# Attention scores over 64-row tiles with a two-head block diagonal of K, and the attention turns written out without a loop

**Trace summary.** One profiled execution on the slowest core, in us unless ns is written; L12 is line 12 of the kernel. 1 busy time (PEld: TensorE's weight loads), 2 busy tenths in 40 slices (PEclk: granted clock), 3 DMA queues, 4 the chain that ended last, 5 costly groups with the idle time before them and its releaser, 6 DMA issues.

```text
span 2621.9 us, 51987 instructions
## 1 busy us (share of the span) xinstructions
PE 2501.5 (95%) x14656; PEld 1942.4 (74%) x14656; DVE 1653.1 (63%) x3534; ACT 1767.8 (67%) x4485; POOL 1123.1 (43%) x1274
## 2 busy tenths in 40 slices
PE   3999999999999999589999999999999999999999
PEld 2676767676767776467888888888888888888887
DVE  5666656565657754475675576576567567657655
ACT  1676667575757777376776696686677668668666
POOL 3343334343434433044454364454445446445445
PEclk8999999898989999799999999999999999999999
DMA  3222222221212211243132122212213213222321
GB/s 110 60 70 63 70 67 66 67 74 59 74 59 78 66 38 50 101 137 105 42 106 87 50 95 88 76 61 97 84 44 105 86 47 99 85 69 70 95 71 61
DMA packets 99872, 198.77 MB, mean 76 GB/s; under 512 B 10928, under 2 KB 10928, under 8 KB 99568
## 3 DMA queue, kind: packets, MB, share of 16 engines
q1 hardware_dynamic: 94576, 179.29, 21.0%
q0 software_dynamic: 5120, 17.31, 2.5%
HBM read 145.66 MB, written 50.86 MB: 75 GB/s over the span
## 4 chain that ended last, share of the span: by engine, by line
issue 29%; POOL 25%; PE 2%; DVE 1%; ACT 1%; POOLq 1%; DMA 0%; SPq 0%; DVEq 0%; ACTq 0%
POOL t_lo L1215 23%; POOL sh_lo L1215 1%; POOLq L1213 1%; DVE ps_u L1584 0%; DVE f_lo L1609 0%; ACT x L1378 0%; DVE t L1591 0%; DMA x<-h 0%; ACT t_hi L1433 0%; PE ps_g L1230 0%; PE fwork L1230 0%; PE ps_u L1230 0%; PE ps_u L1231 0%; PE ps_g L1231 0%; PE ps_u L1232 0%
## 5 line engine op out<-in xcount | busy, mean ns | idle before, releaser
L1215 POOL TENSOR_TENSOR t_lo<-t,t_hi 128x512 fp32r<-128x512 f32 x512 | 664.9, 1299 | 422.3 <-ACT t_hi L1433 422.3
L410 POOL TENSOR_TENSOR probs<-probs,inv 128x512 f32<-128x512 f32 x256 | 265.8, 1041 | 532.4 <-DVE inv L835 531.4
L1584 DVE TENSOR_TENSOR ps_u<-ps_u,square 128x512 f32<-128x512 f32 x512 | 357.2, 698 | 156.1 <-ACT square L1420 150.1
L654 ACT ACTIVATE probs<-ps_s,nmax 128x128 f32<-128x128 f32 x1024 | 363.3, 379 | 79.2 <-DVE nmax L829 74.9
L1433 ACT ACTIVATE t_hi<-t 128x512 fp32r<-128x512 f32 x512 | 320.5, 626 | 118.9 <-PE ps_y L1232 69.3
L1591 DVE TENSOR_TENSOR t<-ps_u,w_all 128x512 f32<-128x512 f32 x512 | 354.1, 692 | 61.2 <-DMA w_all<-w_rows 22.3
L1416 ACT ACTIVATE square<-ps_g 128x512 f32<-128x512 f32 x544 | 319.8, 588 | 92.2 <-PE ps_g L1232 90.1
L1420 ACT ACTIVATE square<-square 128x512 f32<-128x512 f32 x544 | 344.1, 633 | 17.2
L661 ACT ACTIVATE pT<-ps_t 128x512 f32<-128x512 f32 x256 | 154.0, 602 | 121.8 <-PE ps_t L553 121.0
L654 ACT ACTIVATION_READ_ACCUMULATOR probs<-ps_s,nmax 128x1 f32 x1024 | 224.8, 220 | 0.0
L1230 PE MATMUL ps_y<-t_hi,f_hi 128*128 128x512 f32 x512 | 209.8, 410 | 12.4 <-POOL t_lo L1215 12.2
(11 more groups left out here) (198 smaller groups left out, 5363.2 us busy)
## 6 DMA issues: line engine op xcount, KB each, us to landing
w_all<-w_rows SPq DMA_DIRECT2D x256, 256.0 KB, 3.2
h<-h SPq DMA_DIRECT2D x64, 256.0 KB, 2.1
res<-h SPq DMA_DIRECT2D x64, 256.0 KB, 3.1
h<-res SPq DMA_DIRECT2D x64, 256.0 KB, 2.0
x<-h SPq DMA_DIRECT2D x16, 1024.0 KB, 5.6
fres<-h SPq DMA_DIRECT2D x16, 1024.0 KB, 7.3
out<-fres SPq DMA_DIRECT2D x64, 256.0 KB, 2.1
fres<-in_w_ffn SPq DMA_DIRECT2D x14, 512.0 KB, 3.6
```

What stands on the lines that cost most here:

```text
L410: pool.tensor_tensor(probs[:, s % RING, :, :], probs[:, s % RING, :, :], inv[:, s % RING, :].rearrange("p (h o) -> p h o", o=1).to_broadca ...
L654: e = act.activation(probs[:, s % RING, j, :], ps_s[:, b, x, y, i, :], ACT.Exp, bias=nmax[:, b, x, y, i:i + 1], accum_out=total[:, s % RIN ...
L1215: pool.tensor_tensor(lo, t[:, t_slot(j), :], hi.bitcast(F32), ALU.subtract).then_inc(t_lo_done, 1)
L1584: dve.tensor_tensor(dst, product, square[:, j % 2, :], ALU.mult).then_inc(t1_done, 1)
```

**Old kernel.**

| what | before |
|---|---|
| time, median of 3 runs | 2624.29 us (2623.11 to 2624.45) |
| the profiled execution's own time | 2623.72 us |
| its span in the profile | 2621.9 us |
| granted TensorE clock, mean of the span | 0.972 |
| TensorE busy (matmul) | 2501.5 us, 95% |
| TensorE weight loads | 1942.4 us, 74% |
| ScalarE busy | 1767.8 us, 67% |
| VectorE busy | 1653.1 us, 63% |
| GpSimd busy | 1123.1 us, 43% |

**Reference program.**

```python
h = base_weight[x] + lora_A.T[x] @ lora_B.T
x = layernorm(h)
cq  = layernorm(x @ W_dq)  * q_ln_g  + q_ln_b      # 512 -> 128
ckv = layernorm(x @ W_dkv) * kv_ln_g + kv_ln_b     # 512 -> 128
Q, K, V = cq @ W_uq, *split(ckv @ W_ukv)           # 16 heads of 32 each
scores = einsum('bhqd,bhkd->bhqk', q, k) / sqrt(32)
attn = softmax(where(causal, scores, -inf))
h = h + (einsum('bhqk,bhkd->bhqd', attn, v) merged) @ W_o.T
h = h + ffn(layernorm(h))                          # 16 experts, top 8, and a shared one
```

**Patch.**

- Scores. Before, each head is a product over its own 32 rows, into 128 columns: in a pair of slots eight products, in two rounds (y = 0, 1) with the mask between them, and the second round waits for the first. Afterwards K is kept as block diagonals of two heads (`k_diag`): 64 rows of Q against 64 rows of a matrix of 256 columns, in which each head's 32 rows stand in its own 128 columns and the rest is zero. A pair of slots takes the mask first and then four products.
- Copies of K. A bank with K was copied whole by one instruction of ScalarE; now each of its four heads is copied by itself into its block, the first K_ON_DVE[i] of them by VectorE and the others by ScalarE, and each of the two engines frees half of the bank. `k_diag` is zeroed once by GpSimd, after the weights that are staged in it have been split.
- The order. MIDWAY, END, the lags and the lists of who copies what are new: three of seven copies of Q, V and the embedding's transposes leave VectorE for ScalarE.
- The loop. On every engine all 19 turns are written out; the loop is gone.

```diff
@@ -96,44 +96,42 @@
 ROW_TILES = HPC // ROW_HEADS
 ROWS = P // ROW_TILES
-INV_LAG, NORM_LAG = 1, 2
-T_LAG, C_LAG = 3, 3
+INV_LAG, NORM_LAG = 1, 1
+T_LAG, C_LAG = 3, 2
 RING = 8
-PV_LAGS = (6, 5, 6, 5)
-TURN_FIRST, COPY_FIRST = False, True
-MIDWAY = {0: (("art", 0),), 2: (("art", 1), ("k", 1), ("q", 1)), 3: (("h", 1), ("h", 2)),
-          4: (("k", 2), ("v", 1)), 5: (("v", 0), ("v", 2)), 7: (("q", 3),), 8: (("k", 3), ("xt", 0)),
-          9: (("out", 1),), 14: (("wd", 0), ("k", 0)), 15: (("out", 3),)}
-END = {0: (("q", 2), ("h", 0)), 3: (("h", 3),), 5: (("v", 3),), 6: (("out", 0),), 9: (("ct", 0), ("ct", 1)),
-       10: (("xt", 1), ("out", 2)), 11: (("xt", 2),), 12: (("xt", 3),), 15: (("q", 0), ("wd", 1))}
+PV_LAGS = (6, 5, 4, 4)
+TURN_FIRST, COPY_FIRST = True, False
+MIDWAY = {0: (("art", 0), ("art", 1)), 2: (("q", 1),), 3: (("v", 1),), 4: (("v", 3),), 5: (("v", 0),),
+          6: (("k", 2),), 7: (("q", 3), ("k", 3)), 8: (("out", 0),), 9: (("ct", 0), ("ct", 1)),
+          10: (("out", 1), ("k", 0)), 11: (("xt", 0),), 12: (("out", 2), ("xt", 1)),
+          13: (("out", 3), ("xt", 2)), 14: (("wd", 0), ("xt", 3)), 15: (("wd", 1), ("q", 0))}
+END = {0: (("k", 1), ("q", 2)), 2: (("h", 0), ("h", 1)), 3: (("h", 2),), 4: (("v", 2),), 5: (("h", 3),)}
 FRONT = ("art", "h", "xt", "wd")
-STATS_AT, NORM_AT, C_NORM_AT, SPLIT_AT = (3, 5), 7, 4, 13
+STATS_AT, NORM_AT, C_NORM_AT, SPLIT_AT = (3, 6), 10, 5, 14
 C_SEED_AT = 2
-O_HI_AT = {0: 2, 5: 3, 9: 0, 13: 1}
-O_LO_AT = {0: 2, 5: 3, 9: 0, 13: 1}
-GATHER_AT, RSTD_AT, C_RSTD_AT = 7, 6, 3
-INVERT_FIRST = (6, 7, 11, 13, 14)
-ON_DVE = (("art", 1), ("q", 0), ("q", 2), ("q", 3), ("v", 0), ("v", 2), ("v", 3))
+O_HI_AT = {0: 2, 4: 3, 7: 0, 12: 1}
+O_LO_AT = {2: 2, 5: 3, 10: 0, 13: 1}
+GATHER_AT, RSTD_AT, C_RSTD_AT = 8, 7, 3
+INVERT_FIRST = (0, 7, 9, 10, 11, 15)
+ON_DVE = (("art", 0), ("q", 2), ("v", 2), ("v", 3))
+K_ON_DVE = (1, 3, 2, 2)
 DRAINS = 2
-ACT_AHEAD = (("art", 0), ("k", 0), ("k", 1), ("k", 2), ("k", 3), ("q", 1), ("v", 1), ("wd", 0))
-DVE_AHEAD = (("art", 1), ("h", 1), ("h", 2), ("k", 0), ("k", 2), ("out", 1), ("out", 3), ("v", 0), ("v", 2))
+ACT_AHEAD = (("art", 1), ("ct", 0), ("ct", 1), ("k", 0), ("k", 2), ("k", 3), ("q", 0), ("q", 1), ("q", 3), ("v", 1), ("wd", 0), ("wd", 1), ("xt", 1), ("xt", 2))
+DVE_AHEAD = (("art", 0), ("k", 3), ("out", 3))
 ACT_BEHIND = ()
-DVE_BEHIND = (("h", 0), ("out", 2), ("xt", 1), ("xt", 2))
-PAIRS = (GROUPS - 4) // 2
+DVE_BEHIND = ()
 def is_turn(n, which):
...
@@ -232,21 +230,19 @@
         qT = sb("qT", [P, DC, TOK], F32)
 
 
+        k_diag = sb("k_diag", [P, DC, TILES, ROW_HEADS, P], F32)
+        raw = [k_diag[:, :, :, :, :].rearrange("p a b c d -> p (a b c d)")[:, cols] for cols in W_PIECES[:2]]
+        raw.append(res[:, :, :].rearrange("p t k -> p (t k)"))
         v = sb("v", [P, TILES, D], F32)
         probs = sb("probs", [P, RING, HPC, P], F32)
-        nmax = sb("nmax", [P, 2, ROW_TILES, ROW_HEADS, 2], F32)
+        nmax = sb("nmax", [P, 2, ROW_TILES, 2, ROW_HEADS], F32)
         total = sb("total", [P, RING, HPC], F32)
         inv = sb("inv", [P, RING, HPC], F32)
         pT = sb("pT", [P, 4, HPC * P], F32)
         oT_hi = sb("oT_hi", [P, 2, DC, TOK], F32R)
         oT_lo = sb("oT_lo", [P, 2, DC, TOK], F32R)
 
-        kT = sb("kT", [P, DC, TOK], F32)
-        raw = [kT[:, :, :].rearrange("p m k -> p (m k)")[:, 0:W_UQ],
-               probs[:, 0:4, :, :].rearrange("p s j k -> p (s j k)")[:, 0:W_O - W_UQ],
-               res[:, :, :].rearrange("p t k -> p (t k)")]
-
-        ps_s = pb("ps_s", [P, 2, ROW_TILES, ROW_HEADS, 2, P], F32)
+        ps_s = pb("ps_s", [P, 2, ROW_TILES, 2, ROW_HEADS, P], F32)
         ps_t = pb("ps_t", [P, HPC * P], F32)
         ps_o = pb("ps_o", [P, TOK], F32)
         work = pb("work", [P, 2, 512], F32)
...
@@ -421,6 +412,9 @@
                             drained(pool, n, "h", TILES - 1)
                             pick(n + 3)
                         gather(n + 3, step - GATHER_AT)
+                        if is_turn(n, -2) and step == GATHER_AT:
+                            pool.wait_ge(w_lo_done, len(W_PIECES))
+                            pool.memset(k_diag[:, :, :, :, :], 0.0).then_inc(k_zeroed, 1)
                     if step == RSTD_AT and has_part(n, "h", 0):
                         newton_of(2 * NEWTON_OPS * (n + 2), TILES)
                     if step == C_RSTD_AT and has_part(n, "ct", 0):
...
@@ -528,22 +517,15 @@
                     drained(pe, n - (m == 0), "k", m)
                 at_least(pe, exp_done, SLOTS * n + s - 2)
                 banks = ps_s[:, (s // 2) % 2]
-                for y in range(ROW_HEADS):
-                    if y == 1:
-                        pe.wait_ge(rows_free, SLOTS * n + s + 2)
-                    for i in range(2):
-                        for x in range(ROW_TILES):
-                            head = ROW_HEADS * x + y
-                            rows = slice(head * DH, (head + 1) * DH)
-                            mm = pe.matmul(banks[:, x, y, i, :], qT[rows, m, (t + i) * P:(t + i + 1) * P],
-                                           kT[rows, m, (t + i) * P:(t + i + 1) * P],
-                                           start=(y == 0 and i == 0), stop=(y > 0), skip_group_check=True)
-                            if y == 0 and i == 1:
-                                mm.then_inc(rows_free, 1)
-                    if y == 0:
-                        for x in range(ROW_TILES):
-                            pe.matmul(banks[:, x, :, :, :], ident_b[:, :], mask[:, :, :], start=False, stop=False,
-                                      skip_group_check=True)
+                for x in range(ROW_TILES):
+                    pe.matmul(banks[:, x, :, :, :], ident_b[:, :], mask[:, :, :], start=True, stop=False,
+                              skip_group_check=True)
+                for i in range(2):
+                    for x in range(ROW_TILES):
+                        rows = slice(x * ROWS, (x + 1) * ROWS)
+                        mm = pe.matmul(banks[:, x, i, :, :], qT[rows, m, (t + i) * P:(t + i + 1) * P],
+                                       k_diag[rows, m, t + i, :, :], start=False, stop=True,
+                                       skip_group_check=True)
                 mm.then_inc(scores_full, 2)
 
             def probs_turn(n, s):
...
@@ -604,12 +586,7 @@
                     work_on(n, side, END.get(step, ()))
 
             pe.wait_ge(ident_conv, 2)
-            for n in (-2, -1, 0):
-                turn(n, n % 2)
-            with pe.Fori(0, PAIRS) as k:
-                turn(2 * k + 1, 1)
-                turn(2 * k + 2, 0)
-            for n in range(2 * PAIRS + 1, GROUPS + 1):
+            for n in range(-2, GROUPS + 1):
                 turn(n, n % 2)
 
         @block.scalar
...
@@ -641,7 +618,13 @@
                          n, "q", i)
 
             def k_copy(n, i):
-                was_read(act.activation(kT[:, i, :], bank_of(n, "k", i), ACT.Copy), n, "k", i)
+                if is_turn(n, -1):
+                    act.wait_ge(k_zeroed, 1)
+                for j in range(K_ON_DVE[i], HPC):
+                    op = act.activation(k_diag[j * DH:(j + 1) * DH, i, :, j % ROW_HEADS, :],
+                                        bank_of(n, "k", i)[j * DH:(j + 1) * DH, :].rearrange("p (t k) -> p t k", t=TILES),
+                                        ACT.Copy)
+                was_read(op, n, "k", i, 1)
 
             def v_copy(n, t):
                 was_read(act.activation(v[:, t, :], bank_of(n, "v", t), ACT.Copy), n, "v", t)
...
@@ -650,9 +633,9 @@
                 act.wait_ge(max_done, SLOTS * n + s // 2 * 2 + 2)
                 at_least(act, pT_full, SLOTS * n + s - RING + 1)
                 for j in range(HPC):
-                    b, x, y, i = (s // 2) % 2, j // ROW_HEADS, j % ROW_HEADS, s % 2
-                    e = act.activation(probs[:, s % RING, j, :], ps_s[:, b, x, y, i, :], ACT.Exp,
-                                       bias=nmax[:, b, x, y, i:i + 1], accum_out=total[:, s % RING, j:j + 1])
+                    b, x, i, y = (s // 2) % 2, j // ROW_HEADS, s % 2, j % ROW_HEADS
+                    e = act.activation(probs[:, s % RING, j, :], ps_s[:, b, x, i, y, :], ACT.Exp,
+                                       bias=nmax[:, b, x, i, y:y + 1], accum_out=total[:, s % RING, j:j + 1])
                 e.then_inc(exp_done, 1)
 
             def pT_copy(n, s):
...
@@ -815,7 +793,13 @@
                                          bank_of(n, "art", j)[0:3 * RANK, 0:2 * P]), n, "art", j)
 
             def k_copy(n, i):
-                was_read(dve.tensor_copy(kT[:, i, :], bank_of(n, "k", i)), n, "k", i)
+                full(dve, n, "k", i)
+                if is_turn(n, -1):
+                    dve.wait_ge(k_zeroed, 1)
+                for j in range(K_ON_DVE[i]):
+                    op = dve.tensor_copy(k_diag[j * DH:(j + 1) * DH, i, :, j % ROW_HEADS, :],
```

(21 more changed lines are left out.)

**Estimate beforehand.** The prediction took TensorE time in the attention stage to bound the kernel. From 2624 us it took 34 for scores and 55 for loop edges and added 8 for waits: about 2543 us, range 2500 to 2598.

**Effect.** New time over old: 0.975, so faster.

The changed kernel took 2557.8 us (median of 4 runs, 2556.8 to 2559.4) against 2623.7 us before (4 runs, 2622.7 to 2624.5): a ratio of 0.975, 95% interval 0.9733 to 0.9766, or 66 us less.

The account below looks back on a forecast made before the run.

Parts of the forecast that it names:

- 34 us for the scores: Attention scores: eight records of 256 columns replace sixteen of 128, saving 0.2 to 0.3 us per pair, 27 to 41 us.
- 55 us for the loop edges: Five backward jumps of the attention loop: writing the turns out removes issue stops and low clock, about 55 us.
- 8 us against it for longer waits: Attention: twelve more K copies a turn fit, but work banks are held longer; 5 to 10 us lost.
- TensorE sets the pace: Attention stage: TensorE time counts, busy 61.16 of 62.30 us a turn, unless ScalarE or VectorE begins to hold it.
- the turn of 62.3 us: Attention: taken as a turn without a loop edge, with TensorE busy 61.16, ScalarE 43.23 and VectorE 41.02 of 62.30 us.
- 20 us of stops: Five backward jumps: TensorE waits for nothing but issue, 14.6 + 5.1 = 20 us, which should go.
- 35 us of lost clock: Turns behind the five jumps: mean clock 0.86 costs about 9 us each, 7 counted as lost; 35 us.
- the rival of the forecast: Attention: 1.2 us waits for four longer-held K banks, low clock; 168 us lost against 89 gained, about 2703 us; slower 0.08.

**Why the prediction missed its size.**

The forecast was 2543 us, from 34 us for the scores, 55 us for the loop edges and 8 us against it for longer waits. The direction held and the time, 2557.8 us, lay in the range, but one term was far too small. That TensorE sets the pace held, though the turn of 62.3 us that the forecast read as clear of edges has 1.1 us of a stop at its end, and a clear one took 59.3; no term hangs on that.

**The main cause of the gain is the end of the loss at the loop edges.** The kernel before with its turns written out and nothing else changed took 2572.2 us against 2625.5: 53.3 us of the gain. The forecast added 20 us of stops and 35 us of lost clock, 55 us. The 35 counted 7 of some 9 us a jump as lost, without a reason given; that it came out (53.3 less 20 is 33) is in part luck. At each of the five backward jumps TensorE had stood for 2.3 to 3.3 us and then again for 0.4 to 1.5 us. The granted clock was 0.50 (1.2 GHz) for 17.1 us there, from 510.1 to 527.2 us at one of them, and fell ahead of the second stop each time. Written out, the clock was 1.00 (2.4 GHz) in all of these turns and every turn took 59.2 to 59.5 us. The page "Runtime: NRT & Kernel Launch" of the Trainium skill, section "Instruction fetch mechanics", says that a taken branch to a place outside the fetched window makes an engine wait until the code has come; the trace agrees with a stop at every backward jump, which went when the jumps went, but it shows no record of the fetch itself.

**The scores came in at the low end of their range.** The forecast was 27 to 41 us, and 34 in the sum. With the old order, the turns written out and each K bank still copied by one instruction (which leaves the odd heads' columns zero, at the same work for TensorE), the new scores took the kernel from 2572.2 to 2544.3 us: 27.8 us. A record of 256 columns took 133 ns beside 80 ns for one of 128, so eight took 1.06 us in place of 1.28 for sixteen, at the slow end of the 0.96 to 1.07 us that were forecast.

**The step that failed is the price of the K copies.** It had been seen that twelve more copies a turn fit the engines' busy time, and 5 to 10 us of waits were taken for it, 8 in the sum. In the changed kernel, copying each K bank whole again took 19.5 us off (2538.3 us), so the copies by head cost more than twice the term. The total load is not too high (ScalarE is busy 45.5 and VectorE 44.0 of 58.6 us); it is the place that costs: with the copies by head, VectorE normalises 1.1 us later in the turn, and TensorE stands 0.8 us in each turn for `xn`, the normalised rows; with whole copies that wait is 0.1 us. That is 0.7 of the 1.1 us by which a turn grew; the rest is spread over smaller delays and was not placed. A copy of 32 partitions took 589 ns on ScalarE, one of 128 took 597, so splitting a copy by heads multiplies its price. The page "TensorEngine Tiling (Array Packing)" of the Trainium skill, section "PSUM Bottleneck", warns that tiling speeds up TensorE and not the copies out of PSUM, which may then set the pace. These waits agree in part: the copies themselves had grown here, and with whole copies the shorter scores paid.

**The new order was taken for a small matter, and it is what lets the new scores pay where K is copied by head.** Where K is copied whole it brings 6 us (2538.3 us against 2544.3 with the old order), at the edge of the noise, as the 95% intervals of the two ratios to the kernel before overlap; the turns themselves are no shorter (57.4 and 57.2 us), so what gain there is lies ahead of them and behind. Where K is copied by head, the old order took 2616.4 us and the new one takes 2557.8. In the old order (in its slowest run, 2630.0 us) TensorE stood 4.2 us a turn for banks that VectorE held, longest 2.3 us, and the mean clock fell to 0.97. That is the rival of the forecast, longer-held banks and a lower clock: it was real, and the order, which gives three of VectorE's other copies to ScalarE and moves the banks apart, is what keeps it from happening. In the old order the copies cost 72 us (2616.4 less the 2544.3 with whole copies), where the rival had put 168.

The terms measured one after the other: 2625.5, less 53.3 for the loop, less 27.8 for the scores, less 6.0 for the order, plus 19.5 for the copies, is 2557.9 us. Each is the difference of one kernel to the next, so the sum has to close; it sizes the terms along this one way. Beside the forecast's sum the copies are 11.5 us dearer, the scores give 6.2 and the loop 1.7 less, and the order, which had no term of its own, gives 6.0 more: 13.4 of the 14.8 us missed. The other 1.4 is, within rounding, that the kernel before took 2625.5 us beside these runs, and 2624 stood in the sum.

**The terms are not independent.** With the loop put back into the changed kernel it took 2569.3 us, 11.4 more and not 53: there TensorE stopped once at an edge, 1.9 to 2.4 us, and the clock stayed at 1.00 at three of the five edges and was half for 3.4 us at two. An edge cost 2.3 us there, and 10.7 in the kernel before. So of the 56.2 us that the rest of the change gives with the loop kept, an estimated 42 (five times 8.4) are again the loss at the edges. With the new order alone in the kernel before, TensorE stopped twice at an edge, 1.8 to 2.1 and 1.7 to 2.4 us, the clock fell to 0.50 for 10.2 us, and the kernel took 2603.1 us. So the new order with the new scores and copies keeps most of the clock through an edge, and the order by itself does not. Whether it is the scores, the copies of K or the place of the code in the loop that removes the second stop was not settled.

**What to carry to other kernels.**

At a loop edge, read the clock of the turn behind it as well as the stop itself: here the stops were 20 us of some 55. Before splitting a copy out of PSUM by partitions, count each piece as a whole copy, and see which engine holds the bank that TensorE needs next; a new shape of work and the order that suits it are best judged together: with the turns written out, the new scores and copies lost 44 us in the old order and gained 14 with the new one. And since remedies for one loss overlap (writing out the loop alone 53 us, order, scores and copies with the loop kept 56 us, all together 66 to 68), their gains aren't to be added up without a run that has both.

**What the runs showed of the hardware.**

The length of a stop at an edge did not by itself decide whether the clock fell. In the kernel before it fell to 0.50 at all five edges, from 0.8 us ahead of the end of the first stop (of 2.3 to 3.3 us) to 1.1 us behind it, and always ahead of the second stop. With the new order alone it fell at all five, 0.2 to 1.9 us behind the end of a first stop of 1.8 to 2.1 us. With order, scores and copies new and the loop kept it fell at two of five, behind stops of 2.23 and 2.32 us, and not behind stops of 2.35, 2.19 and 1.93 us. It stayed low for 17.1, 10.2 and 3.4 us in the three kernels. So in the kernel before the second stop cannot be what made it fall; why it stays low for such different times is open.

What four transposes of probabilities cost depends on what comes next: some 0.55 us to the next start when the products with V followed in the kernel before, and mostly 0.41 us in the changed one, where as a rule products of 256 or 512 columns follow them. In the kernel before, too, it was 0.35 us where a product of 512 columns from `cT_hi` followed. In sum the transposes fell from 8.6 to 7.1 us a turn with the new order. The turn did not get shorter by it: with each K bank copied whole it was 57.2 us in the old order and 57.4 in the new one.
